# Cosine attention of a language-model tower: its four rounds run as one sequence, the second norm taken from the first one's statistics, and half of the partner sum moved from TensorE to GpSimd

### Which function is being tuned?

```python
def _ln(x, g, b, eps=1e-05):
    mu = jnp.mean(x, axis=-1, keepdims=True)
    var = jnp.mean((x - mu) ** 2, axis=-1, keepdims=True)
    return (x - mu) * jax.lax.rsqrt(var + eps) * g + b
# query = _layernorm(h)            first norm, no gain
qn = _ln(query, g1, b1)            # second norm, of rows that are already normed
q = jax.nn.relu(_phm(qn, ...)); k = jax.nn.relu(_phm(query, ...)); v = _phm(query, ...)
idx = np.pi / 2 * jnp.arange(1, L + 1) / L         # L = 8 sequences
q_ = concat([q * sin(idx), q * cos(idx)]); k_ = concat([k * sin(idx), k * cos(idx)])
kv = einsum('nld,nlm->ndm', k_, v)
z = 1.0 / maximum(einsum('nld,nd->nl', q_, k_.sum(axis=1)), 1e-6)
attn = einsum('nld,ndm->nlm', q_, kv) * z[..., None]
attn = attn + qn
out = _ln(attn, g2, b2)            # the tail begins with this norm
```

### Which lines change?

`norm_turn` loses its gain, shift and statistics of its output, and hands its own mean, variance and inverse deviation out. The second norm's inverse deviation comes from them (`again`, 32 columns), its mean is taken as zero; the gain and shift of a round's rows, and their transposes, are made inside the cosine block: rounds 0 and 1 at its start, rounds 2 and 3 during rounds 1 and 2. VectorE and GpSimd go through the 32 tiles without a loop instruction, and VectorE's collecting runs on across the ends of rounds. GpSimd adds partners 4 to 7 onto 0 to 3 after its multiply, and TensorE adds four partners instead of eight.

```diff
...
@@ -187,7 +187,7 @@
     nc.vector.tensor_tensor(var, var, m2e, ALU.add)
 
 
-def norm_turn(nc, m, sems, tag, src, keep, xT, gain=None, shift=None, leave_moments=False):
+def norm_turn(nc, m, sems, tag, src, keep, xT, kept_stats=None):
 
 
 
@@ -196,11 +196,8 @@
     STEPS = TILES // G
     DONE = m.norms * STEPS
     m.norms += 1
-    WIDE = 8
     with ExitStack() as c:
-        mean = c.enter_context(nc.sbuf_tensor("ln_mean" + tag, [P, TILES], F32))
-        var = c.enter_context(nc.sbuf_tensor("ln_var" + tag, [P, TILES], F32))
-        rstd = c.enter_context(nc.sbuf_tensor("ln_rstd" + tag, [P, TILES], F32))
+        mean, var, rstd = kept_stats or [c.enter_context(nc.sbuf_tensor("ln_" + n + tag, [P, TILES], F32)) for n in ("mean", "var", "rstd")]
         ring = None
         if keep is None:
             ring = c.enter_context(nc.sbuf_tensor("xhat" + tag, [P, 2 * G, D], F32))
@@ -220,23 +217,8 @@
                 if keep is None and i % G == 0 and step >= 2:
                     v.wait_ge(turned, DONE + step - 1)
                 op = nc.vector.tensor_scalar(row(i), src[:, i, :], mean[:, i:i + 1], rstd[:, i:i + 1], ALU.subtract, ALU.mult)
-                if i % G == G - 1 and gain is None:
+                if i % G == G - 1:
                     op.then_inc(rows_ready, 1)
-                    if leave_moments and step:
-                        v.wait_ge(rows_ready, DONE + step)
-                        for j in range((step - 1) * G, step * G):
-                            moments(nc, m, j, keep)
-                if gain is not None and i % WIDE == WIDE - 1:
-                    v.drain()
-                    part = keep[:, i - WIDE + 1:i + 1, :]
-                    for other, how in ((gain, ALU.mult), (shift, ALU.add)):
-                        nc.vector.tensor_tensor(part, part, other.rearrange("p (o d) -> p o d", o=1).to_broadcast((P, WIDE, D)), how)
-                        last = v.drain()
-                    last.then_inc(rows_ready, WIDE // G)
-            if leave_moments:
-                v.wait_ge(rows_ready, DONE + STEPS)
-                for j in range(TILES - G, TILES):
-                    moments(nc, m, j, keep)
 
         @block.tensor
         def _(pe):
@@ -1705,8 +1687,9 @@
         with ExitStack() as c2:
             sb2 = lambda n, sh, dt=F32: c2.enter_context(nc.sbuf_tensor(n, sh, dt))
             qnT = sb2("qnT", [P, DC, TOKENS])
-            norm_turn(nc, m, sems, "_query", m.resid, rows, m.xT, leave_moments=True)
-            norm_turn(nc, m, sems, "_qn", rows, rows, qnT, gains[:, 0, :], gains[:, 1, :])
+            stats = [sb2("query_" + n, [P, TILES]) for n in ("mean", "var", "rstd")]
+            again = sb2("query_again", [P, TILES])
+            norm_turn(nc, m, sems, "_query", m.resid, rows, m.xT, kept_stats=stats)
 
             V = sb2("cos_v", [P, BATCH, D])
             K = sb2("cos_k", [P, 2, BATCH, D])
@@ -1720,6 +1703,10 @@
             psV = c2.enter_context(nc.psum_tensor("psV_cos", [P, 2, 512], F32))
             psSum = c2.enter_context(nc.psum_tensor("psSum_cos", [P, 2, 512], F32))
             block = c2.enter_context(nc.Block())
+            TURNS = BATCH // 2
+            LATE = 2
+            turned_no = lambda it, j: j + 1 if it == 0 else TURNS + (it - 1) * (BATCH + TURNS) + BATCH + j + 1
+            value_no = lambda it, l: TURNS + it * (BATCH + TURNS) + l + 1
 
             @block.sync
             def _(sp):
@@ -1730,8 +1717,9 @@
 
                 def projection(x, out, src, n):
                     it, l = n // BATCH, n % BATCH
+                    at = l * SEQ + it * P
                     for ch in range(DC):
-                        nc.tensor.matmul(out, src[:, ch, bass.ds(l * SEQ + it * P, P)], W[:, x, ch, :], start=(ch == 0), stop=False)
+                        nc.tensor.matmul(out, src[:, ch, at:at + P], W[:, x, ch, :], start=(ch == 0), stop=False)
                     return nc.tensor.matmul(out, m.ones3[:], m.bias_parts[:, x, :], start=False, stop=True)
 
                 def keys(n):
@@ -1740,21 +1728,41 @@
                     projection(1, psK[:, n % 2, 0:D], m.xT, n).then_inc(s["made"], 1)
 
                 def queries(n):
+                    pe.wait_ge(s["v_kept"], START + turned_no(n // BATCH, n % BATCH // 2))
                     if n >= 2:
                         pe.wait_ge(s["multiplied"], START + n - 1)
                     projection(0, psQ[:, n % 2, 0:D], qnT, n).then_inc(s["asked"], 1)
 
+                def turn_queries(it):
+                    pe.wait_ge(s["normed"], START + it + 1)
+                    for j in range(TURNS):
+                        number = turned_no(it, j)
+                        if number > 2:
+                            pe.wait_ge(s["v_kept"], START + number - 2)
+                        for ch in range(DC):
+                            for i in range(2):
+                                tr = nc.tensor.transpose(psV[:, (number - 1) % 2, (ch * 2 + i) * P:(ch * 2 + i + 1) * P],
+                                                         rows[:, (2 * j + i) * SEQ_TILES + it, ch * P:(ch + 1) * P], m.ident[:])
+                        tr.then_inc(s["v_made"], 1)
+
+                def values(it, l):
+                    number = value_no(it, l)
+                    pe.wait_ge(s["v_kept"], START + number - 2)
+                    projection(2, psV[:, (number - 1) % 2, 0:D], m.xT, it * BATCH + l).then_inc(s["v_made"], 1)
+
                 for n in range(BATCH):
                     keys(n)
+                turn_queries(0)
                 queries(0)
                 queries(1)
                 for it in range(SEQ_TILES):
-                    for n in range(it * BATCH, (it + 1) * BATCH):
-                        if n >= 2:
-                            pe.wait_ge(s["v_kept"], START + n - 1)
-                        projection(2, psV[:, n % 2, 0:D], m.xT, n).then_inc(s["v_made"], 1)
-                    for n in range(it * BATCH, (it + 1) * BATCH):
+                    for l in range(BATCH):
+                        values(it, l)
+                    for l in range(BATCH):
+                        n = it * BATCH + l
                         if it < SEQ_TILES - 1:
+                            if l == LATE:
+                                turn_queries(it + 1)
                             keys(n + BATCH)
                         if n + 2 < TILES:
                             queries(n + 2)
@@ -1762,9 +1770,9 @@
                         pe.wait_ge(s["mixed"], START + n + 1)
                         if n >= 2:
                             pe.wait_ge(s["summed"], START + n - 1)
-                        for partner in range(BATCH):
+                        for partner in range(BATCH // 2):
                             mm = nc.tensor.matmul(psSum[:, n % 2, 0:D], m.ident[:], mix[:, n % 2, partner, :],
-                                                  start=(partner == 0), stop=(partner == BATCH - 1))
+                                                  start=(partner == 0), stop=(partner == BATCH // 2 - 1))
                         mm.then_inc(s["sum_made"], 1)
 
             @block.scalar
@@ -1776,45 +1784,72 @@
                     act.wait_ge(s["made"], START + n + 1)
                     nc.scalar.activation(K[:, it % 2, l, :], psK[:, n % 2, 0:D], ACT.Relu).then_inc(s["kept"], 1)
 
+                def keep_turned(it):
+                    for j in range(TURNS):
+                        number = turned_no(it, j)
+                        act.wait_ge(s["v_made"], START + number)
+                        for i in range(2):
+                            at = (2 * j + i) * SEQ + it * P
+                            op = nc.scalar.copy(qnT[:, :, at:at + P], psV[:, (number - 1) % 2, :].rearrange("p (c i n) -> p c i n", c=DC, i=2)[:, :, i, :])
+                        op.then_inc(s["v_kept"], 1)
+
+                act.wait_ge(s["shares"], START + 1)
+                nc.scalar.activation(again[:], again[:], ACT.Sqrt, bias=m.eps[:]).then_inc(s["roots"], 1)
                 for n in range(BATCH):
                     keep_keys(n)
+                keep_turned(0)
                 for it in range(SEQ_TILES):
                     if it:
                         act.wait_ge(s["mixed"], START + BATCH * it)
-                    for n in range(it * BATCH, (it + 1) * BATCH):
-                        act.wait_ge(s["v_made"], START + n + 1)
-                        nc.scalar.copy(V[:, n % BATCH, :], psV[:, n % 2, 0:D]).then_inc(s["v_kept"], 1)
+                    for l in range(BATCH):
+                        number = value_no(it, l)
+                        act.wait_ge(s["v_made"], START + number)
+                        nc.scalar.copy(V[:, l, :], psV[:, (number - 1) % 2, 0:D]).then_inc(s["v_kept"], 1)
                     if it < SEQ_TILES - 1:
-                        for n in range((it + 1) * BATCH, (it + 2) * BATCH):
-                            keep_keys(n)
+                        for l in range(BATCH):
 ```

(93 more changed lines are left out.)

### What does the profiler show before the change?

The page is one execution under the profiler, slowest core; times in us unless marked ns, Lnnn a source line. Parts: engine busy times, 40 slices in busy tenths (PEclk is TensorE's granted clock), DMA queues, the critical chain, the costliest instruction groups (busy, mean ns, idle before and its releaser), DMA issues. The chain is left out here.

```text
span 3375.9 us, 50460 instructions
## 1 busy us (share of the span) xinstructions
PE 2714.3 (80%) x12880; PEld 1587.7 (47%) x12880; DVE 2357.5 (70%) x8033; ACT 1712.2 (51%) x4263; POOL 480.1 (14%) x641
## 2 busy tenths in 40 slices
PE   5884887887777888778787875689989689859999
PEld 3562333333333333333333334568878466645665
DVE  3655998999999999999999976312212867884342
ACT  2324887888878888878888851012212211002221
POOL 3210000000000000000000000253662023420000
PEclk9875787888878888878879887589999689988999
DMA  1324111101111111111102003135654000000000
GB/s 26 120 99 96 42 43 32 49 25 49 34 41 41 33 49 32 43 35 39 49 25 61 10 16 103 52 138 175 203 173 171 26 1 1 1 29 7 13 13 19
DMA packets 131774, 186.90 MB, mean 55 GB/s; under 512 B 23851, under 2 KB 100098, under 8 KB 126355
## 3 DMA queue, kind: packets, MB, share of 16 engines
q1 hardware_dynamic: 118019, 125.14, 12.7%
q0 software_dynamic: 13456, 58.89, 5.2%
HBM read 126.92 MB, written 68.32 MB: 58 GB/s over the span
## 5 line engine op out<-in xcount | busy, mean ns | idle before, releaser
L793 ACT ACTIVATE sgn<-X,nthr 128x512 bf16<-128x512 f32 x1024 | 722.9, 707 | 107.1 <-DVE nthr L990 105.4
L657 PE MATMUL psS_at<-k_ring,q_ring 128*128 (+1 forms) x1024 | 451.0, 491 | 325.7 <-DVE Z L1101 120.6
L657 PEld LDWEIGHTS psS_at<-k_ring,q_ring 128*128 (+1 forms) x1024 | 107.0, 110 | 624.4 <-issue 537.3
L800 ACT ACTIVATE PT<-psT_at 128x512 f32<-128x512 f32 x512 | 290.2, 590 | 192.2 <-PE psT_at L709 191.2
L793 ACT ACTIVATE sgn<-X,thr 128x512 bf16<-128x512 f32 x512 | 363.1, 712 | 13.8 <-DVE X L901 12.2
L901 DVE TENSOR_SCALAR_CACHE_REDUCE X<-psS_at 128x512 f32<-128x512 f32 x512 | 336.7, 686 | 42.0 <-PE psS_at L657 29.8
L894 DVE TENSOR_SCALAR_CACHE_REDUCE M<-X,thr 128x512 bf16<-128x512 f32 x512 | 359.9, 742 | 0.0
L703 PEld LDWEIGHTS psT_at<-turn,Z 128*128 128x128 bf16 x2048 | 192.1, 118 | 167.7 <-issue 88.2
L703 PE MATMUL psT_at<-turn,Z 128*128 128x128 bf16 x2048 | 250.1, 258 | 21.4 <-ACT PT L800 18.8
L706 PE MATMUL psT_at<-maxT,pick 24*128 24x128 bf16 x2048 | 242.4, 250 | 0.0
L709 PE MATMUL psT_at<-q_ring,k_ring 128*128 (+1 forms) x512 | 242.3, 473 | 0.0
(11 more groups left out here) (360 smaller groups left out, 4861.6 us busy)
## 6 DMA issues: line engine op xcount, KB each, us to landing
q_ring<-q_parts SPq DMA_DIRECT2D x256, 64.0 KB, 2.4
k_ring<-k_parts SPq DMA_DIRECT2D x256, 64.0 KB, 2.3
moe_in<-empty_row SPq DMA_DIRECT2D x32, 314.4 KB
group_rows<-moe_in SPq DMA_DIRECT2D x39, 258.0 KB, 5.2
v_rows<-v_stage SPq DMA_DIRECT2D x8, 1024.0 KB, 4.3
v_now<-v_rows SPq DMA_DIRECT2D x32, 256.0 KB, 3.4
moe_rows<-moe_out SPq DMA_DIRECT2D x8, 1024.0 KB, 8.4
q_parts<-parts SPq DMA_DIRECT2D x16, 384.0 KB, 2.6
```

The source lines that it names most:

```text
L657: return nc.tensor.matmul(psS[:, i, :], flat(ring[0][:, bass.ds(r, 1), i * P:(i + 1) * P]), flat(ring[1][:, bass.ds(r, 1), :]), start=True ...
L793: nc.scalar.activation(sgn[:, 1 if which else 0, ST * u + i, :], X[:, held, ST * u + i, :], ACT.Sign, bias=bias, accum_out=cnt[:, which, S ...
L800: nc.scalar.activation(PT[:, u, j, :], psT[:, j % 2, :], ACT.Exp).then_inc(s["exped"], 1)
```

### How fast was the old version?

| | us |
|---|---|
| median of 3 executions (3366.26 to 3368.01) | 3367.72 |
| the profiled execution | 3377.75 |
| its span | 3375.9 |
| first norm: first row op to last statistics | 2655.92 to 2676.8 |
| second norm, with turning | 2677.59 to 2714.5 |
| first score of the cosine attention begins | 2731.49 |
| last sum is collected | 2991.52 |
| tail (last norm, output projection, block feed-forward) | 2993 to 3375.9 |

### What was predicted before the run?

VectorE was taken to set the pace in the rounds. From 3367.7 us, 34 off at the front, 24 added for GpSimd's second operation and 6 off between rounds gave about 3352 us, range 3322 to 3370.

### What happened to the run time?

| | before | after |
|---|---|---|
| median of 20 executions, us | 3368.45 | 3359.61 |
| lowest to highest | 3362.94 to 3377.97 | 3352.28 to 3361.95 |
| profiled execution, its span | 3377.75, 3375.9 | 3355.38, 3353.6 |

What follows compares the result with a forecast made beforehand.

Steps and rivals of the forecast that it cites:

- The front: Ahead of the rounds: removing the second norm's 37.7 us stage and shrinking the first, less added query work, gains about 34 us.
- The first norm: At the front: freed of its statistics, it should shrink by about 5 us.
- the transposes of the queries with small operations: Between keys and first query: turning the first round's queries adds some 7 us, small operations about 2 us.
- The step from one tile to the next: In the rounds: weighting held 0.6 to 1.2 us per tile, period from 6.99 to 7.6 to 8.2 us, 24 us more.
- The sign: Kernel before, weighting at 2809.64: took 1.27 us instead of 0.29, ending 0.15 us after GpSimd's multiply, so it seems to wait.
- The add itself: GpSimd's second operation per tile: 1.9 us from half the multiply's 3.68, or 2.5 us from a plain sum's 1267 ns.
- The pauses between rounds: Gaps still set by remaking the values; half the sum and joined collecting, less gain and shift, give back about 6 us.
- TensorE has slack, so halving its sum brings little: In the rounds: VectorE sets the pace and TensorE has slack, so halving TensorE's sum by itself brings little.
- The way to a slower kernel: Add of 2.5 us or more holds weighting and division, 1.6 us per tile, 51 in all: 3379 us; slower had chance 0.14.

### Why was the prediction right?

The time was forecast at 3352 us, 16 us below the 3367.7 known then, with a range of 3322 to 3370. It came to 3359.6 us against 3368.45 for the kernel before, 10.8 us less by the ratio of 0.9968. The main cause: everything from the first norm to the first score became 47.6 us shorter (30.29 us instead of 77.90), and GpSimd's added operation took 32 us back. With that add taken out, and TensorE summing all eight partners again, the kernel took 0.9873 of the time before instead of 0.9968, and the stretch of the rounds took 262.97 us instead of 296.56. The time came out near the forecast partly by luck, as two errors of about 15 us offset each other.

- **The front, forecast at -34 us, measured at -47.6.** Right in its mechanism: the second norm's stage went in whole (37.1 us), and the first norm shrank as it no longer takes statistics of its output. Mis-sized in two terms. The first norm was to give 5 us and gave 7.7. And the transposes of the queries with small operations were to add 9 us between keys and first query; instead that stretch went from 16.8 to 14.0 us. The forecast took the keys at the granted clock of the kernel before (0.66). With the second norm gone, in which TensorE had been busy 15.07 of 37.70 us, it had 1.00 there, and the four matmuls of a key took about 1.13 us in all eight, where five of them had taken over 2.0. No run shows the clock's part by itself.
- **The step from one tile to the next, forecast at 7.6 to 8.2 us and +24 us, measured at 7.78 us and 32 x 0.79 = +25.** Right, and so is the reason, that VectorE's weighting with the cosines, which has two SBUF inputs, waits for GpSimd's add to end. The sign was a single weighting of 1.27 us, instead of 0.29, in the kernel before that ended 0.15 us after GpSimd's multiply. In the kernel after it took 1.09 us in the middle of a round; with the cosines read from PSUM it took 0.29 us under a running add, and with an add whose result nobody reads it still took 1.11. The add itself was bounded by 1.9 and 2.5 us and took 2.35. The Trainium skill, "GPSIMD Engine Reference", section "3.1 Elementwise — side-by-side cycle accounting", gives 4497 ns for a GpSimd add of 2048 fp32 elements; half of it, 2.25 us, is an estimate from that page, and the measured 2.35 is near it.
- **The pauses between rounds, forecast at -6 us, measured at +9.7.** This step failed. It took the halved sum for shorter, expected joined collecting to give time back, and left out that the add also runs at a round's start. The last sum of a round, halved to 8 instructions, took 3.78, 3.68 and 3.07 us against 3.72 for 16, because it ran in part or whole at TensorE's lower clock (0.50 granted where it took 3.78). Joining the rounds gave nothing back: with eight partners on TensorE and no add, the pauses with the first and last tile came to 262.97 - 32 x 6.99 = 39.3 us, against 37.9 before, as GpSimd still stood idle 14.23 us (14.40 before) while the values were remade. The growth comes with the add, and mostly with its result being waited for: at two of the three round starts VectorE waits 1.8 and 3.1 us for the first product's add, and in the kernel whose add nobody waits for the pauses came to 37.9 us again, though VectorE's small maximum and division were held there by up to 3.4 us too. That kernel also sums eight partners on TensorE, so the two are not wholly apart.
- **TensorE has slack, so halving its sum brings little.** Right: without GpSimd's add, summing four partners in place of eight (the other four left out) moved the kernel from 3329.2 to 3326.9 us only, with overlapping intervals.
- **The way to a slower kernel** (3379 us) had the add hold both the weighting and the division in each tile. It did hold the division, but only once, at the start of the first round (2.20 us instead of 0.29); within a round the division came when GpSimd was idle.

So two errors offset each other by luck: the front was 14 us better than forecast, and the pauses 16 us worse.

### What carries over to other kernels?

An idle engine is not free: before moving work to GpSimd, look which VectorE operations with two SBUF inputs would start while it runs, and price the move by how much longer they would be held; here 75 us of adding on an otherwise idle GpSimd cost 32 us, and TensorE's relief was worth at most 5. An input moved to PSUM can free such an operation: the cosines read from there gave back 16 of the 32 us. A norm's block that is removed also removes TensorE's idleness ahead of the next matmuls, so price what follows at the clock it will get then. When a change has parts, take each alone: without GpSimd's add the rest of this change took 0.9873 of the time before, against 0.9968 with it. The gain of that rest lies ahead of the first score; the joining of the rounds shows none (pauses of 39.3 us against 37.9).

### What did the runs show of the hardware?

- VectorE's small maximum, 128x16 with one SBUF input and a constant, is held as well when GpSimd runs: 3.60 us at 2686.82 in the kernel after, where GpSimd's multiply had started 0.1 us earlier, against 0.17 us. It was so once in the kernel before too (3.45 us at 2743.82), and in the kernel after the add held it three times more (1.85 us). The reduction of the eight partners' products by head was not held: it took 2285 to 2287 ns in all tiles.
- With half the instructions in its sum TensorE was granted less clock (0.84 in the rounds after, 0.98 before; without the add 0.88 with four partners and 0.96 with eight), so that much of what was saved in instructions went into longer ones: 527 ns in the mean against 397. Within a round this cost nothing, as the step was 6.99 us with four partners and with eight; at the ends of rounds the halved sum was little or no shorter for it.
